# Value products after each pair of query tiles, and the second batch's routing inside the expert tiles

**Profile.** The page is one execution under the profiler, slowest core; times in us unless marked ns, Lnnn a source line. Parts: engine busy times, 40 slices in busy tenths (PEclk is TensorE's granted clock), DMA queues, the critical chain, the costliest instruction groups (busy, mean ns, idle before and its releaser), DMA issues.

```text
span 215.9 us, 3561 instructions
## 1 busy us (share of the span) xinstructions
PE 171.9 (80%) x1071; PEld 141.0 (65%) x1071; DVE 137.0 (63%) x408; ACT 102.6 (48%) x254; POOL 118.4 (55%) x137
## 2 busy tenths in 40 slices
PE   8679759999998599998268789979999399997000
PEld 3248538999995489997046668868888388885000
DVE  2878967965649987975353985544656135587415
ACT  2144628555647462681126346646665136655013
POOL 1686901694046801777720047777777777777700
PEclk9999979999999969999955999999999769999555
DMA  6999990101000000111191001115812117213253
GB/s 216 385 247 168 151 165 3 49 5 49 0 0 0 5 0 0 52 49 49 51 233 52 0 24 49 52 53 136 253 50 62 51 56 237 64 58 112 73 173 133
DMA packets 19760, 19.22 MB, mean 89 GB/s; under 512 B 1857, under 2 KB 16833, under 8 KB 19617
## 3 DMA queue, kind: packets, MB, share of 16 engines
q1 hardware_dynamic: 15872, 12.37, 24.4%
q0 software_dynamic: 2496, 5.13, 7.5%
q10 hardware_dynamic: 1376, 1.52, 2.2%
HBM read 9.80 MB, written 9.21 MB: 88 GB/s over the span
## 4 chain that ended last, share of the span: by engine, by line
PE 53%; DVE 20%; POOL 10%; issue 8%; DMA 5%; ACT 2%; POOLq 1%; ACTq 0%; DVEq 0%
PE S L1133 9%; POOL xs L399 7%; DVE x_normed L619 6%; PE S L1118 5%; PE S L1120 5%; PE S L1119 5%; PE PT L1125 4%; PE PT L1003 4%; PE PT L1103 3%; PE MI L937 2%; PE MI L938 2%; PE MI L939 2%; DVE pT_lo L651 2%; PE S L937 2%; DVE neg_max L644 2%
## 5 line engine op out<-in xcount | busy, mean ns | idle before, releaser
L409 POOL DMA_INDIRECT placed<-probs_and_stage,output_rows x46 | 44.3, 963 | 14.0 <-issue 8.8
L852 DVE TENSOR_TENSOR x_normed_T<-x_normed_T,S 128x256 f32<-128x256 f32 x46 | 19.3, 420 | 25.7 <-ACT x_normed_T L545 25.6
L1133 PE MATMUL S<-w_rows,probs_and_stage 128*128 x184 | 30.3, 289 | 6.0 <-issue 4.9
L1133 PEld LDWEIGHTS S<-w_rows,probs_and_stage 128*128 128x128 f32 x184 | 24.8, 196 | 11.0 <-issue 8.5
L399 POOL DMA_INDIRECT xs<-x_normed,slots x16 | 15.8, 987 | 29.4 <-DVE slots L749 25.2
L553 ACT COPY probs_and_stage<-PT 128x256 f32<-128x256 f32 x46 | 17.2, 373 | 22.5 <-PE PT L1125 22.5
L651 DVE TENSOR_TENSOR pT_lo<-PT,pT_hi 128x512 fp32r<-128x512 f32 x32 | 20.6, 682 | 8.1 <-ACT pT_hi L477 8.1
L477 ACT CAST pT_hi<-PT 128x512 fp32r<-128x512 f32 x32 | 17.5, 590 | 16.9 <-PE PT L1003 16.8
L545 ACT ACTIVATE x_normed_T<-S 128x256 f32<-128x256 f32 x46 | 17.7, 385 | 15.5 <-PE S L1120 15.4
L1118 PE MATMUL S<-w_hi,e_hi 128*128 x46 | 23.2, 503 | 0.0
L644 DVE TENSOR_REDUCE neg_max<-S 128x1 f32<-128x1024 f32 x16 | 19.5, 1218 | 2.0 <-PE S L939 1.8
(11 more groups left out here) (126 smaller groups left out, 381.1 us busy)
## 6 DMA issues: line engine op xcount, KB each, us to landing
xs<-zero SPq DMA_DIRECT2D x2, 1483.5 KB, 22.3
probs_and_stage<-w SPq DMA_DIRECT2D x8, 256.0 KB, 5.8
pT_lo<-xs SPq DMA_DIRECT2D x2, 838.5 KB, 7.1
w_rows<-w SPq DMA_DIRECT2D x1, 1024.0 KB, 8.4
s_tokens<-placed SPq DMA_DIRECT2D x4, 256.0 KB, 3.7
out<-x_tokens SPq DMA_DIRECT2D x8, 128.0 KB, 1.9
sT_hi<-placed ACTq DMA_DIRECT2D x4, 256.0 KB, 4.0
pT_lo<-xs SPq DMA_DIRECT2D x2, 387.0 KB, 4.4
```

The costliest lines, as they stand in the source:

```text
L409: nc.gpsimd.indirect_dma_start(placed[b][:, :], bass.IndirectOffsetOnAxis(ap=dest[:, i:i + 1], axis=0), y[:, i % Y_PLACES, :], None).then_ ...
L1133: ins = pe.matmul(S[:, 1, u * GW:u * GW + D], hT[:, u, k * P:(k + 1) * P], w2s[:, bass.ds(e, 1), k, :].rearrange("p a n -> p (a n)"), star ...
```

**Old kernel.**

| what | value |
|---|---|
| median of 3 runs | 217.47 us |
| the profiled execution: its time, its span | 217.69 us, 215.9 us |
| PE busy, DVE busy, ACT busy, POOL busy | 171.9, 137.0, 102.6, 118.4 us |
| placements on POOL (L409) | 46, 963 ns each |
| layer norm on DVE (L619), 128x128 | 32, mean 504 ns |
| chain that ended last | PE 53%, DVE 20%, POOL 10%, issue 8%, DMA 5% |

**Task.**

```python
def attn(x, W_spin, b_spin, W_global, W_J, beta):
    s = einsum('bni,oi->bno', x, W_spin) + b_spin
    glob = einsum('bmd,od->bmo', s.mean(1, keepdims=True), W_global)
    scores = einsum('bnd,bmd->bnm', einsum('bnd,od->bno', s, W_J), s) / sqrt(128)
    return tanh(beta * (s + glob + einsum('bnm,bmd->bnd', softmax(scores), s)))

def ffn(x, gate_w, w1, w2, w3):          # one batch: 1024 tokens, 8 experts, H = 256
    top_scores, sel = top_k(softmax(x @ gate_w.T), 2)
    # each token goes to its two experts; rows sorted by expert
    y = grouped(silu(xs @ w1[e]) * (xs @ w3[e])) @ w2[e]
    return scatter_add(y * top_scores)

x = x + attn(layernorm(x), ...)
x = x + ffn(layernorm(x), ...)
```

**Change tried.** AV shares follow from tile 2 on, two at a time, where the shares of a group came in blocks of up to seven. R(0) comes after tile 12, where it came after tile 11. X2 and LG of groups 2 and 3 and R(1) move from the places around the start of the expert tiles to the ends of expert tiles 1, 2, 4, 5 and 8 (R(1) from tile 2). The idle matmuls after OT(3) (STAY_WARM) are gone. GpSimd places the first six output tiles of batch 0 ahead of scatter(1), and computes the third group's standard deviations ahead of the last four DMAs of scatter(0). The layer norm is a scalar_tensor_tensor with a broadcast operand in place of a tensor_scalar, and that of group 2 comes ahead of the first row maximum. All 23 expert numbers of a batch are loaded at once, batch 0's at attention tile 15, batch 1's at expert tile 20.

```diff
@@ -39,11 +39,11 @@
 CHUNKS = [(0, 4), (4, 10), (10, ST)]
 HALF = 12
 WARM_UP = 17
-STAY_WARM = 10
 Y_PLACES = 26
 QUAD = 4
-BATCH = 15
-PEELED = 2 * QUAD
+TABLE_AT = 20
+FIRST_PLACED = 6
+PEELED = 3 * QUAD
 LAST = (SLOT_TILES // QUAD - 1) * QUAD
 
 
@@ -72,17 +72,16 @@
 
 
 START = [("xT", 0), ("xT", 1), ("sT", 0), ("sT", 1), ("e", 0), ("V", 0), ("V", 1), ("G", 0)]
-BEFORE = {1: [("e", 1), ("xT", 2)], 2: [("xT", 3)], 3: [("V", 3)], 4: [("G", 1)], 5: [("e", 2)], 6: [("e", 3)],
-          7: [("OT", 0)], 8: [("OT", 1)], 9: [("LG", 0)], 14: [("OT", 2)]}
-AFTER = {1: [("sT", 2)], 2: [("sT", 3)], 3: [("V", 2)],
-         4: 3 * [("AV", 0)], 5: 3 * [("AV", 0)], 6: 2 * [("AV", 0)] + [("AV", 1)], 7: 7 * [("AV", 1)],
-         8: [("X2", 0)], 10: [("X2", 1), ("AV", 2), ("LG", 1)], 11: 2 * [("AV", 2)] + [("R", 0), ("AV", 2)],
-         12: 2 * [("AV", 2)], 13: 2 * [("AV", 2)], 14: 2 * [("AV", 3)], 15: 6 * [("AV", 3)]}
-
-EARLY = [("OT", 3), ("X2", 2), ("LG", 2)]
-MIDDLE = [("X2", 3)]
-LATE = {0: [("LG", 3)], 2: [("R", 1)]}
-ORDER = (START + [use for i in range(TILES) for use in BEFORE.get(i, []) + AFTER.get(i, [])] + EARLY + MIDDLE +
+BEFORE = {6: [("e", 3)], 8: 4 * [("AV", 1)], 10: [("LG", 0)]}
+AFTER = {0: [("e", 1), ("xT", 2)], 1: [("sT", 2), ("xT", 3)], 2: 2 * [("AV", 0)] + [("sT", 3)],
+         3: 2 * [("AV", 0)] + [("V", 2)], 4: 2 * [("AV", 0)] + [("V", 3)], 5: 2 * [("AV", 0)] + [("G", 1), ("e", 2)],
+         6: 3 * [("AV", 1)] + [("OT", 0)], 7: [("AV", 1)], 8: [("OT", 1)], 9: [("X2", 0)],
+         10: 2 * [("AV", 2)] + [("X2", 1)], 11: [("LG", 1)] + 2 * [("AV", 2)], 12: 2 * [("AV", 2)] + [("R", 0)],
+         13: 2 * [("AV", 2)], 14: 2 * [("AV", 3)] + [("OT", 2)], 15: 6 * [("AV", 3)]}
+
+EARLY = [("OT", 3)]
+LATE = {1: [("X2", 2)], 2: [("LG", 2)], 4: [("X2", 3)], 5: [("LG", 3)], 8: [("R", 1)]}
+ORDER = (START + [use for i in range(TILES) for use in BEFORE.get(i, []) + AFTER.get(i, [])] + EARLY +
          [use for t in sorted(LATE) for use in LATE[t]])
 
 
@@ -388,11 +387,12 @@
                 nc.gpsimd.tensor_tensor(xt[:, grp(g), :], xt[:, grp(g), :], arg[:, g % 2, :, :],
                                         ALU.add).then_inc(x1_ready, 1)
 
-            def scatter(b):
-
-                pool.wait_ge(slots_ready, b + 1)
-                pool.wait_ge(xs_zeroed[b], 16)
-                for t in range(NT):
+            def scatter(b, first, end):
+
+                if first == 0:
+                    pool.wait_ge(slots_ready, b + 1)
+                    pool.wait_ge(xs_zeroed[b], 16)
+                for t in range(first, end):
                     pool.wait_ge(again_ready, GB * b + t // GT + 1)
                     for k in range(K):
                         src = xn_again[b][:, t, :] if k == 1 else xn[:, b * NT + t, :]
@@ -400,10 +400,10 @@
                             xs[b][:, :], bass.IndirectOffsetOnAxis(ap=slots[:, b, k, t:t + 1], axis=0),
                             src, None).then_inc(scattered[b], 16)
 
-            def place_outputs(b):
+            def place_outputs(b, first, end):
 
                 pool.wait_ge(dest_ready, b + 1)
-                for t in range(ST):
+                for t in range(first, end):
                     i = b * ST + t
                     pool.wait_ge(y_ready, i + 1)
                     nc.gpsimd.indirect_dma_start(
@@ -419,26 +419,28 @@
             split_v(1)
             add_global(0)
             split_w13(1)
+            split_w13(2)
             mean_field(1)
-            split_w13(2)
+            split_w13(3)
             split_v(2)
             split_v(3)
+            split_w13(4)
             add_global(1)
-            split_w13(3)
-            split_w13(4)
+            split_w13(5)
+            split_w13(6)
             residual(0)
             inv_std(GROUPS)
+            split_w13(7)
             residual(1)
-            split_w13(5)
             inv_std(GROUPS + 1)
-            split_w13(6)
-            split_w13(7)
-            scatter(0)
+            scatter(0, 0, NT - 2)
             inv_std(GROUPS + 2)
+            scatter(0, NT - 2, NT)
             inv_std(GROUPS + 3)
-            scatter(1)
-            for b in range(NB):
-                place_outputs(b)
+            place_outputs(0, 0, FIRST_PLACED)
+            scatter(1, 0, NT)
+            place_outputs(0, FIRST_PLACED, ST)
+            place_outputs(1, 0, ST)
 
         @block.scalar
         def _(act):
@@ -502,8 +504,14 @@
                 act.wait_ge(gate_sub, b + 1)
                 nc.scalar.activation(r64[:, 1, :, :], r64[:, 0, :, :], ACT.Exp).then_inc(gate_exp, 1)
 
+            summed = {g: 0 for g in range(GROUPS)}
+
             def evacuate(kind, n):
-                if kind == "xT":
+                if kind == "AV":
+                    summed[n] += 1
+                    if summed[n] == SHARES and n < GROUPS - 1:
+                        evac_oT(n)
+                elif kind == "xT":
                     evac_xT(n)
                 elif kind == "sT":
                     evac_sT_hi(n)
@@ -513,8 +521,7 @@
                     evac_G(n)
                 elif kind == "X2":
                     evac_x2T(n)
-                    if 0 < n < 3:
-                        copy_again(n)
+                    copy_again(n)
 
             act.wait_ge(w_in, 16)
             for kind, n in START[:6]:
@@ -525,18 +532,16 @@
                 evac_pT_hi(i)
                 for kind, n in BEFORE.get(i, []):
                     evacuate(kind, n)
+                if i == 9:
+                    tanh(1)
                 if i + 1 < TILES:
                     softmax_exp(i + 1)
                 if i == 7:
                     tanh(0)
-                if i == 8:
-                    tanh(1)
                 for kind, n in AFTER.get(i, []):
                     evacuate(kind, n)
-                if i == 8:
-                    copy_again(0)
-                if i in (6, 7, 13):
-                    evac_oT({6: 0, 7: 1, 13: 2}[i])
+                if i == 12:
+                    gate_softmax_exp(0)
             tanh(2)
             evac_oT(3)
 
@@ -553,17 +558,11 @@
                 nc.scalar.copy(hT[:, u, :], PT[:, 1, u * H:(u + 1) * H]).then_inc(hT_ready, 1)
 
 
-            gate_softmax_exp(0)
             tanh(3)
-            for kind, n in EARLY:
-                evacuate(kind, n)
             slotT_hi(0, 0)
             slotT_hi(1, 1)
             silu(0, 0)
-            for kind, n in MIDDLE:
-                evacuate(kind, n)
             slotT_hi(2, 0)
-            copy_again(3)
             for t in range(PEELED):
                 if t >= 1:
                     evac_hT(t - 1, (t - 1) % 2)
@@ -616,8 +615,9 @@
                 dve.wait_ge(rstd_ready, n + 1)
                 for j in range(GT):
                     i = (n % GROUPS) * GT + j
-                    ins = nc.vector.tensor_scalar(xn[:, i, 0:D], xt[:, i, :], mv[:, i, 0:1],
-                                                  rstd[:, i:i + 1], ALU.subtract, ALU.mult)
+                    ins = nc.vector.scalar_tensor_tensor(out=xn[:, i, 0:D], in0=xt[:, i, :], scalar=mv[:, i, 0:1],
+                                                         in1=rstd[:, i:i + 1].to_broadcast([P, D]),
+                                                         op0=ALU.subtract, op1=ALU.mult)
                 ins.then_inc(xn_ready, 1)
 
             def evac_sT_lo(q):
@@ -818,34 +818,34 @@
 
             for kind, n in START[:6]:
                 evacuate(kind, n)
+            normalise(2)
             row_max(0)
             row_max(1)
             evac_s(1)
-            normalise(2)
             for i in range(TILES):
-                if i != 8:
-                    evac_pT_lo(i)
+                evac_pT_lo(i)
+                if i == 10:
+                    normalise(GROUPS + 1)
                 for kind, n in BEFORE.get(i, []):
                     evacuate(kind, n)
-                if i == 8:
-                    normalise(GROUPS)
-                    evac_pT_lo(i)
-                if i + 2 < TILES and i != 11:
+                if i + 2 < TILES:
                     row_max(i + 2)
                 for kind, n in AFTER.get(i, []):
                     evacuate(kind, n)
-                if i == 11:
-                    row_max(i + 2)
 
                 if i == 0:
                     normalise(3)
-                if i in (7, 8):
-                    stats_after(i - 7)
+                if i == 7:
+                    stats_after(0)
+                if i == 8:
+                    normalise(GROUPS)
                 if i == 9:
-                    normalise(GROUPS + 1)
+                    stats_after(1)
+                if i == 13:
+                    tile_table(0)
+                    gate_values(0)
             residual(2)
             stats(GROUPS + 2)
-            tile_table(0)
 
             def hidden(t, u):
                 dve.wait_ge(silu_ready, t + 1)
@@ -862,27 +862,35 @@
```

(65 more changed lines are left out.)

**Outcome.** New time over old: 1.024, so slower.

The changed kernel takes 222.37 us (median of 10 runs, 221.88 to 223.99) against 217.44 us before (10 runs): ratio 1.024, 95% interval 1.020 to 1.028, so 2.4% slower. Some executions fall into a slower state, with a lower granted clock; the medians and ratios in this document leave them out. The ratios are worked out from the single executions and differ a little from the quotients of the medians. The profiled execution took 222.56 us with a span of 220.7 us, 4.8 us more than the 215.9 us before.

The account below looks back on a forecast made before the run. GpSimd's gapless DMA queue behind scatter(1) was taken to set the end: batch 1's slots 7.2 us later against 7.6 us of placements moved ahead, about -0.4 us in sum, giving 217.0 us, range 212.5 to 221.0.

Parts of the forecast that it names:

- the end is the time of batch 1's slots plus GpSimd's queue: End of kernel: start of scatter(1), released by batch 1's slots, plus 78.7 us of GpSimd's DMAs, plus the tail.
- some 23.5 us from the start of the experts to the slots: First expert tiles: with R(1) at tile 8, batch 1's slots come at 110 + 23.5 = 133.5 us.
- strongest way to a slower kernel: First expert tiles: routing stretches cold-clock tiles, slots at 137 us, GpSimd's queue ends 3 us later, time 221 us.
- Early value products and the cheaper layer norm should win back about 7 us of that: Attention stage, 20 to 40 and 60 to 80 us: about 7 us of TensorE's idle time won back.
- Scatter(0) then starts near 83 us: End of attention stage: batch 0's scatter starts near 83 us, against 85.75 us before; experts then near 110 us.
- Ranking one attention tile later costs about 4 us: Attention stage: ranking batch 0 one tile later costs about 4 us ahead of scatter(0).
- An unchanged tail of some 11 us: After GpSimd's last DMAs: the rest of the kernel stays at some 11 us.
- TensorE would wait some 8 us for batch 1's rows and still end ahead of GpSimd: Expert tile 20: TensorE waits some 8 us, ends tiles near 201 us, GpSimd at 204 to 205 us.

**Why the prediction was wrong.**

The main cause. The kernel is slower because batch 1's slots, and with them its scatter, come 11.7 us later (137.53 against 125.82 us), while only 7.6 to 7.9 us of GpSimd's work was taken from behind them. With 56 instead of 62 indirect DMAs there, the last placement starts at 207.53 us instead of 203.71 us: 3.8 us. The tail after it, output landing, gather and final additions, grew from 12.2 to 13.2 us. Together this is the 4.8 us of the profiles. The slots come late because the logits and ranks of batch 1 moved into expert tiles 2 to 8, the ranks from tile 2 to tile 8: from the first expert transpose to the slots it is 24.1 us instead of 13.2 us, and only 0.8 of the 11.7 us is a later first transpose. Six tiles of 1.48 us are 8.9 of these 10.9 us. With this routing put back at the start of the tiles (and the scatter ahead of all placements again), but the new attention stage kept, it was 13.2 us again. With the ranks at tile 11 instead of 8, the scatter of batch 1 and the last placement came 5.5 us later, and the kernel took 1.042 of the time before (1.034 to 1.050).

The prediction gave 217.0 us, between 212.5 and 221.0 us, near enough no difference; the time is 222.4 us. The miss of 5.4 us is about 3.4 us of a later start of the experts, 0.6 us more from there to the slots, 0.5 us between the slots and the scatter that they release, which the prediction took for one time, and 0.9 us of tail.

- That the end is the time of batch 1's slots plus GpSimd's queue was right. In all eight profiles the last placement starts 69.9 to 70.2 us after the slots with 56 DMAs and 77.8 to 77.9 us with 62. With the six early placements put back behind the scatter the queue grew by 7.8 us, and TensorE's last output stayed at 65 us after the slots.
- That it would be some 23.5 us from the start of the experts to the slots was right: 24.1 us. Other executions show how far the clock moves it: 25.9 us with the granted clock at 0.50 from 115 to 120 us, 23.7 us with it full. The prediction's strongest way to a slower kernel, tiles stretched at a cold clock, gave slots at 137 us and a time of 221 us. The slots did come at 137.5 us, but mostly from the late start: that agreement is luck.
- The step that failed is "Early value products and the cheaper layer norm should win back about 7 us of that" (of TensorE's idle time), and with it "Scatter(0) then starts near 83 us". It started at 87.4 us, later than the 85.75 us before, and the first expert transpose came at 113.4 us and not at 110 us (the prediction's own terms add up to 110.9 us). That is 3.4 us of the miss. TensorE's busy time grew by 2.55 us in the two stretches that were priced, but batch 0's slots hang on a chain of another kind: from the transposed output of group 1 over tanh, residual, statistics, standard deviation, layer norm, logits and the choice of experts, from 64.9 us on mostly on VectorE. Its head came later, since the new order puts group 1's last value products behind tile 8's transposes and its transposed output behind the scores of tile 10: the transpose is at 64.67 us instead of 63.03 us, the tanh argument at 66.22 us instead of 63.74 us. The chain itself became only 0.8 us shorter, and the slots are written at 86.94 us instead of 85.28 us. In all six profiles with the new attention stage this tanh argument starts later (64.5 to 66.8 us) than in the two with the old one (63.7 us), and the slots follow it by 20.7 us. No run moved the transposed output alone, so the order as the cause of the later head is read from the tables and timelines. The new attention stage with everything else as before took 1.011 of the time before (1.001 to 1.022): no gain, and a cost of anything from 0.1% to 2%. How much of the 2.4% it makes is therefore open; in its profile it was 0.5 us.
- "Ranking one attention tile later costs about 4 us" can't be read off as a term of its own. What shows is 2.4 us of VectorE's work, the low parts of tile 12 and the next row maximum, between the choice of experts and the ranks.
- The layer norm operation, called cheaper, was not. Four 128x128 normalisations took 3.26 and 3.17 us while GpSimd was computing, against 2.52, 2.50 and 3.31 us with the old operation, and 1.14 us against 1.11 us where GpSimd was idle. Group 1's layer norm did fall from 3.31 to 1.14 us, because GpSimd's work no longer lay beside it. The operation's share of the end wasn't measured by itself.
- "An unchanged tail of some 11 us" did not stay unchanged. The prediction counts it from one interval of 1.27 us behind the start of the last placement; counted so it was 10.9 us before and 11.9 us after (12.2 and 13.2 us from the start of the placement), with the last gather at 4.96 us instead of 4.22 us. Over the profiles it varied by the same 1.0 us; what decides it stays open.
- That TensorE would wait some 8 us for batch 1's rows and still end ahead of GpSimd was right: between two expert transposes, at 153.02 and 162.85 us, it lost 8.4 us over one tile's 1.48 us, and the copy of its last output began at 202.66 us, 4.9 us before its placement. Of the 8.4 us, 5.9 us carry the mark "issue" at the place where 23 expert numbers are loaded, and only 0.8 us names the rows.

Two smaller suspects: VectorE's 3.1 us of layer norm and statistics, which the change put behind the first expert tiles' low parts, and the half clock at which TensorE starts them after 12 us without work. With that VectorE work moved into the wait, the slots stayed at 50.0 us after the start of batch 0's scatter (50.1 us in the changed kernel); with the clock kept full by idle matmuls they were at 51.0 us, of which about 1.1 us is the idle matmuls' own delay (an estimate). The kernels took 1.016 (1.007 to 1.025) and 1.017 (1.011 to 1.024) of the time before, and these intervals don't exclude a gain of 1% or more over the changed kernel's 1.024. Neither alone is the main cause. Whether both together would bring something wasn't tried.

With the late routing alone, on the old attention stage, the kernel took 1.026 of the time before (1.014 to 1.038). That run also held a load of 23 expert numbers on TensorE's path, some 2.6 us or 1.2%, that the changed kernel doesn't have there. So it shows that the late routing by itself makes the kernel slower, but not by how much.

**What to carry to other kernels.**

Where one engine works through a queue without a gap to the end, look for what releases the first item: a microsecond there is a microsecond at the end, while work moved out of the queue counts only against what it delays in front. Hiding a small serial computation in the slack of a pipeline costs it whole pipeline steps, so it belongs in the earliest ones if a long queue waits for its result. And idle time of the busiest engine is a gain only for work that waits for that engine; follow the chain behind the next release point before pricing it.

**What the runs showed of the hardware.**

TensorE's clock came back after a wait at different times in the same program. After some 12 us without a matmul the first expert tiles started at half speed, 1.2 GHz (0.50 from 110 to 115 us), and the next 5 us had a granted clock of 0.74 in the changed kernel, 0.67 with the ranks at tile 11, 0.63 with VectorE's work first and 0.50 with the placements moved, where 120 to 125 us had 0.65. By "TensorE: Matmul & The Clock Gate" of the Trainium skill, section "What's actually happening", the number of matmuls at the low clock varies from run to run of the same kernel; the traces agree. In the attention stage three of the six profiles with the same attention code had a dip of the clock: 0.71 from 20 to 25 us in the changed kernel, 0.77 from 20 to 25 us with the ranks at tile 11, 0.66 from 10 to 15 us with the placements moved. Their scatter(0) started at 87.4, 88.0 and 87.5 us. The three without a dip started it at 86.5, 85.7 and 85.7 us. So up to 2.3 us of the time of scatter(0) in any single profile of this kernel is chance, and what followed had to be compared from its start.

VectorE's layer norm took longer beside GpSimd's work, in both forms. The old form took 3.31 us for four at 71.73 us, with GpSimd splitting weights, 2.52 us at 20 us, and 1.11 us where GpSimd was idle; the new form took 3.26 us and 3.17 us at 16 and 28 us, and 1.14 us where GpSimd was idle. By "SBUF — State Buffer" of the Trainium skill, section "Who interferes with whom", both an instruction in a two-port mode, which the old form can enter, and one with two SBUF inputs, which the new form is, contend with GpSimd, the latter with its reads; the traces agree as far as the new form doesn't escape: 3.17 to 3.26 us against 1.14 us.
